# Feed-forward layers of a four-layer model: the high part of the activations from a second Gelu, all second weights split on GpSimd

## The chip, the cores and the metric

The kernel runs on one core of a Trainium2 chip. The metric is the device time of one execution in microseconds (us). Three runs of the kernel before took 1011.62, 1011.92 and 1013.49 us, a median of 1011.92.

## The reference

The model has four layers over x of 8 sequences of 128 tokens with 256 features, in fp32: a grouped cross attention, a non-local block, a decoder block with two cross attentions of 16 heads, and a block with a self and a cross attention. The last two end in a feed-forward part, and this is what the change touches:

```
h = gelu(h @ w_fc1 + b_fc1, approximate=False) @ w_fc2 + b_fc2
return x + h
...
ln_out = layernorm(x, ln3_s, ln3_b)
mlp_out = gelu(ln_out @ w1 + b1) @ w2 + b2
return x + mlp_out
```

In both, h is a layer norm of x, the hidden width is 1024, and the result is added to x. The second uses the tanh form of Gelu.

## The kernel before

The function `feed_forward` (L1712) is called twice, once as "ff2" for the third layer (its result goes to the next attention) and once as "ff3" for the last (its result is written out). I call the two calls ff2 and ff3.

Every product of two fp32 matrices is made of three products of rounded parts. A matrix is split into a high part, its value rounded to fp32r, and a low part, the difference. `split_product` (L82) issues low times high, high times low and high times high (L87 to L89), and leaves out low times low.

The 1024 tokens are handled in two halves of 512, and the hidden width in eight chunks of 128 columns (FC = 8). Chunk j = 0 to 7 is the first half of the tokens, j = 8 to 15 the second (NJ = 16). For each chunk TensorE makes six matmuls of 512 columns into one of four banks (L1783). It waits for the split of that chunk's first weights (L1781) and for the bank, by the count acted, of the chunk four back (L1782). ScalarE takes the Gelu of the bank with the bias into act_full, which has two buffers (L1812), after a wait for the low part of two chunks back (L1811). VectorE makes the high part by a cast (L1824) and the low part by a subtraction (L1826). After all 16 chunks TensorE makes the second layer: for each of eight sequences 24 matmuls of 256 columns (L1793), once all second weights are split (L1787) and the low parts of that half are there (L1790). VectorE adds each result to x (L1835), once GpSimd has added the bias b2 to x (L1766).

The first half's layer norm is ready when a call begins. The second half's is made inside it: VectorE's statistics and normalisation come first (L402 to L424), TensorE turns it at chunk AHEAD = 2 (L1778, L436), ScalarE evacuates it into two pieces, one for each 128 features, ahead of its Gelu of chunk 2 (L1806, L446), and VectorE splits these pieces into h_hi and h_lo (L458, L460), one behind chunk 2 and one behind chunk 4 (L1828). TensorE needs both before chunk 8 (L1774).

The weights: GpSimd splits the first weights, a chunk at a time, by a cast (L1753) and a subtraction (L1756). The second weights' high parts are casts of ScalarE, one ahead of each of its first eight Gelus (L1809), and GpSimd makes the low parts (L1762), then the additions of b2 (L1766), and in ff2 the power for the next layer's norm (L1769). All engines work through their instructions in the order written; the semaphores are the only ties. The sync engine loads the next layer's weights at the start of ff2 and writes the result in ff3.

Of the kernel before, what the change touches and what calls it, by code (L numbers as in the profile page):

```python
# [18 lines left out]
ACT = mybir.ActivationFunctionType  # L19
# [57 lines left out]
def f32_view(ap):  # L77

    return ap.bitcast(F32)


def split_product(pe, out, lhs, rhs, start, stop):  # L82

    n = len(lhs)
    for k in range(n):
        (lh, ll), (rh, rl) = lhs[k], rhs[k]
        pe.matmul(out, ll, rh, start=start and k == 0, stop=False)  # L87
        pe.matmul(out, lh, rl, start=False, stop=False)  # L88
        mm = pe.matmul(out, lh, rh, start=False, stop=stop and k == n - 1)  # L89
    return mm  # L90
# [1621 lines left out]
def feed_forward(env, name, gamma, beta, w1, w2, b1, b2, func, w_in=None, load_next=None, ahead=None,  # L1712
                 out=None):


    nc = env.nc
    F = w1.shape[2]
    FC = F // P
    with ExitStack() as stack:
        sb = env.scoped(stack)  # L1720
        w1_hi, w1_lo = sb(name + "_w1_hi", [P, KC, F], F32R), sb(name + "_w1_lo", [P, KC, F], F32R)
        w2_hi, w2_lo = sb(name + "_w2_hi", [P, FC, D], F32R), sb(name + "_w2_lo", [P, FC, D], F32R)
        with ExitStack() as first:


            norm = Norm(env, env.scoped(first), name + "_ln", gamma, beta, 1e-5, env.bank[6:8], halves=(1,))
        act_hi = sb(name + "_act_hi", [P, NHALF, FC, HALF], F32R)
        act_lo = sb(name + "_act_lo", [P, NHALF, FC, HALF], F32R)
        if ahead:

            ahead = Norm(env, sb, name + "_ahead", ahead[0], ahead[1], 1e-5, env.bank[0:2], like=norm,
                         halves=(0,))
        act_full = sb(name + "_act", [P, 2, HALF])
        w_hi_done, w_lo_done = env.sem(name + "_w_hi"), env.sem(name + "_w_lo")
        w2_hi_done = env.sem(name + "_w2_hi_done")
        b2_added = env.sem(name + "_b2")
        up, acted = env.sem(name + "_up"), env.sem(name + "_acted")
        hi_done, lo_done = env.sem(name + "_hi"), env.sem(name + "_lo")
        out_up, added = env.sem(name + "_out_up"), env.sem(name + "_added")
        stored = env.sem(name + "_stored")  # L1740
        NJ = FC * NHALF
        AHEAD = 2
        block = stack.enter_context(nc.Block())

        @block.gpsimd
        def _(pool):
            if w_in:
                pool.wait_ge(*w_in)

            count = 0  # L1750
            for f in range(FC):
                cols = slice(f * P, (f + 1) * P)
                pool.tensor_copy(w1_hi[:, :, cols], w1[:, :, cols]).then_inc(w_hi_done, 1)  # L1753
                count += 1
                pool.wait_ge(w_hi_done, count)
                pool.tensor_tensor(w1_lo[:, :, cols], w1[:, :, cols], f32_view(w1_hi[:, :, cols]), ALU.subtract)\  # L1756
                    .then_inc(w_lo_done, 1)
                if f == 1:
                    norm.pool_all(pool)
            for f in range(FC):  # L1760
                pool.wait_ge(w2_hi_done, f + 1)
                pool.tensor_tensor(w2_lo[:, f, :], w2[:, f, :], f32_view(w2_hi[:, f, :]), ALU.subtract)\  # L1762
                    .then_inc(w_lo_done, 1)
            pool.wait_ge(norm.normed, 4)
            for b in range(0, B, 2):
                pool.tensor_tensor(env.x[:, b:b + 2, :], env.x[:, b:b + 2, :],  # L1766
                                   b2[:, :].unsqueeze(1).to_broadcast([P, 2, D]), ALU.add).then_inc(b2_added, 1)
            if ahead:
                ahead.pool_all(pool)  # L1769

        @block.tensor
        def _(pe):
            for half in range(NHALF):
                norm.pe_wait(pe, half)  # L1774
                cols = slice(half * HALF, (half + 1) * HALF)
                for f in range(FC):
                    j = half * FC + f
                    if j == AHEAD:  # L1778
                        norm.pe_all(pe)
                    fs = slice(f * P, (f + 1) * P)  # L1780
                    pe.wait_ge(w_lo_done, f + 1)  # L1781
                    wait(pe, acted, j - 3)  # L1782
                    split_product(pe, env.bank[j % 4][:, :],  # L1783
                                  [(w1_hi[:, c, fs], w1_lo[:, c, fs]) for c in range(KC)],
                                  [(env.h_hi[:, c, cols], env.h_lo[:, c, cols]) for c in range(KC)], True, True)\
                        .then_inc(up, 1)
            pe.wait_ge(w_lo_done, 2 * FC)  # L1787
            for b in range(B):
                half, k = divmod(b, 4)
                pe.wait_ge(lo_done, FC * (half + 1))  # L1790
                wait(pe, added, b - 3)
                cols = slice(k * S, (k + 1) * S)
                split_product(pe, env.bank[4 + b % 4][:, 0:D],  # L1793
                              [(act_hi[:, half, f, cols], act_lo[:, half, f, cols]) for f in range(FC)],
                              [(w2_hi[:, f, :], w2_lo[:, f, :]) for f in range(FC)], True, True)\
                    .then_inc(out_up, 1)
                if ahead and b == 6:
                    ahead.pe_all(pe)

        @block.scalar  # L1800
        def _(act):
            if w_in:
                act.wait_ge(*w_in)
            for j in range(NJ):
                f = j % FC
                if j == AHEAD:  # L1806
                    norm.act_all(act)
                if j < FC:
                    act.activation(w2_hi[:, j, :], w2[:, j, :], ACT.Copy).then_inc(w2_hi_done, 1)  # L1809
                act.wait_ge(up, j + 1)  # L1810
                wait(act, lo_done, j - 1)  # L1811
                act.activation(act_full[:, j % 2, :], env.bank[j % 4][:, :], func, bias=b1[:, f:f + 1])\  # L1812
                    .then_inc(acted, 1)
            if ahead:
                ahead.act_all(act)

        @block.vector
        def _(dve):
            norm.dve_stats(dve, 1)
            norm.dve_normalise(dve, 1)  # L1820
            for j in range(NJ):
                half, f = divmod(j, FC)
                dve.wait_ge(acted, j + 1)
                dve.tensor_copy(act_hi[:, half, f, :], act_full[:, j % 2, :]).then_inc(hi_done, 1)  # L1824
                dve.wait_ge(hi_done, j + 1)
                dve.tensor_tensor(act_lo[:, half, f, :], act_full[:, j % 2, :],  # L1826
                                  f32_view(act_hi[:, half, f, :]), ALU.subtract).then_inc(lo_done, 1)
                if j in (AHEAD, AHEAD + 2):  # L1828
                    norm.dve_split(dve, 1, [(j - AHEAD) // 2])
            for b in range(B):  # L1830
                if ahead and b == B - 1:
                    ahead.dve_split(dve, 0)
                dve.wait_ge(b2_added, b // 2 + 1)
                dve.wait_ge(out_up, b + 1)  # L1834
                dve.tensor_tensor(env.x[:, b, :], env.bank[4 + b % 4][:, 0:D], env.x[:, b, :], ALU.add)\  # L1835
                    .then_inc(added, 1)
                if ahead and b == 3:
                    dve.wait_ge(added, 4)
                    ahead.dve_stats(dve, 0)
                    ahead.dve_normalise(dve, 0)  # L1840

        @block.sync
        def _(sp):
            if load_next:
                load_next(sp)
            if out is not None:
                for b in range(B):
                    sp.wait_ge(added, b + 1)
                    sp.dma_start(out[b], env.x[:, b, :]).then_inc(stored, 16)
                sp.wait_ge(stored, 16 * B)  # L1850
# [80 lines left out]
def wait(engine, sem, value):  # L1931

    if not isinstance(value, int) or value > 0:
        engine.wait_ge(sem, value)
# [642 lines left out]
```

## Time and profile before

| | |
|---|---|
| median of 3 runs | 1011.92 us |
| the profiled execution's own time | 1011.39 us |
| its span in the profile | 1009.6 us |
| mean granted clock of TensorE | 0.976 |
| busy: TensorE, VectorE, ScalarE, GpSimd | 935.8, 673.6, 523.3, 404.6 us |

The profile is of one execution. Its span lies 1.8 us under the time of that execution. A granted clock of 1 is 2.4 GHz. Times in the rows are counted from the start of the span. An engine's idle time before an instruction stands in brackets with what ended it. The ends of matmuls are modelled, so their starts are the better measure. In the names of engines PE is TensorE, PEld its loading of weights, DVE VectorE, ACT ScalarE, POOL GpSimd, SP the sync engine.

### The profile page before, as it was taken

The page shows a single profiled execution, that of the slowest core. Times are in us where ns is not written, and L with a number is a line of the kernel's source. Part 1 is how long each engine was busy: PE and PEld are TensorE (multiplying, and loading weights), DVE is VectorE, ACT ScalarE, POOL GpSimd, SP SyncE. Part 2 cuts the span into 40 slices and gives each one's busy share as a digit, 9 for nine tenths or more (in the row PEclk, how much of TensorE's full clock was granted, in tenths as well). Part 3 has the DMA queues.
Part 4 walks back from the last instruction along what each step waited for, and adds up shares of the span by engine and source line. Part 5 has one row for each costly group of instructions (what it writes and reads, how often), then busy time and mean ns, then how long its engine had stood idle before and what let it go on. Part 6 is the DMA issues. An engine that isn't in the chain of part 4 may idle for free. (4 is left out here: it accounts for less than half of the span.)

```text
span 1009.6 us, 22159 instructions
## 1 busy us (share of the span) xinstructions
PE 935.8 (93%) x7153; PEld 791.7 (78%) x7153; DVE 673.6 (67%) x2252; ACT 523.3 (52%) x1503; POOL 404.6 (40%) x469
## 2 busy tenths in 40 slices
PE   5989988999999999998999999999789889999788
PEld 5746667898989999877989999998568767776568
DVE  3277778556665566575566656657794899999692
ACT  2457755554445554435555454554341668888540
POOL 2188855211332133212023312300370897887570
PEclk9889999999999999999999999999899899999899
DMA  3340003001110011000111000000220000000001
GB/s 118 79 141 2 2 2 105 8 30 39 43 42 10 31 42 42 11 32 12 32 43 43 24 18 10 0 0 1 99 92 1 1 1 2 2 2 2 1 1 43
DMA packets 30582, 30.51 MB, mean 30 GB/s; under 512 B 2955, under 2 KB 29478, under 8 KB 30502
## 3 DMA queue, kind: packets, MB, share of 16 engines
q1 hardware_dynamic: 29158, 28.34, 9.1%
q10 hardware_dynamic: 1344, 1.15, 0.4%
q8 instruction: 45, 0.74, 0.3%
q14 instruction: 35, 0.29, 0.1%
HBM read 28.43 MB, written 1.05 MB: 29 GB/s over the span
## 5 line engine op out<-in xcount | busy, mean ns | idle before, releaser
L1558 ACT ACTIVATE la_probs<-bank,la_nmax 128x129 f32<-128x129 f32 x256 | 92.1, 365 | 225.1 <-DVE la_nmax L1645 225.1
L1655 DVE COPY la_probsT<-bank 128x256 f32<-128x256 f32 x128 | 53.9, 421 | 160.7 <-PE bank L1437 160.7
L1313 POOL CAST la_wo_hi<-la_wo_raw 128x512 fp32r<-128x512 f32 x16 | 9.8, 615 | 321.5 <-PE bank L89 321.3
L87 PE MATMUL bank<-la_wo_hi,la_o_lo 128*128 128x256 f32 x256 | 82.7, 323 | 1.2 <-DVE x L1676 1.2
L1450 PE MATMUL bank<-la_probsT,la_v 128*128 128x128 f32 x512 | 79.4, 278 | 3.2 <-DVE la_o_lo L1671 2.6
L1663 DVE TENSOR_SCALAR la_probs_n<-la_probs,la_rinv 128x129 f32<-128x129 f32 x256 | 78.0, 347 | 4.5
L1415 PE MATMUL bank<-la_kT,la_qT 128*128 128x130 f32 x512 | 79.2, 277 | 1.9 <-ACT la_qT L1541 1.0
L87 PE MATMUL bank<-la_w_hi,ctx_lo 128*128 128x256 f32 x256 | 72.5, 283 | 1.1 <-ACT la_v L1549 1.1
L1415 PEld LDWEIGHTS bank<-la_kT,la_qT 128*128 128x128 f32 x512 | 68.0, 190 | 6.5 <-issue 6.2
L1450 PEld LDWEIGHTS bank<-la_probsT,la_v 128*128 128x128 f32 x512 | 67.0, 191 | 7.2 <-issue 7.0
L88 PE MATMUL bank<-la_w_lo,ctx_hi 128*128 128x256 f32 x256 | 72.2, 282 | 0.0
L89 PE MATMUL bank<-la_w_hi,ctx_hi 128*128 128x256 f32 x256 | 72.1, 282 | 0.0
L88 PE MATMUL bank<-la_wo_lo,la_o_hi 128*128 128x256 f32 x256 | 72.0, 281 | 0.0
L89 PE MATMUL bank<-la_wo_hi,la_o_hi 128*128 128x256 f32 x256 | 71.9, 281 | 0.0
L863 POOL TENSOR_TENSOR a_masked<-a_nmax,a_masked 128x512 f32<-128x512 f32 x64 | 64.5, 1042 | 16.9 <-DVE a_nmax L1043 16.9
L1043 DVE CUSTOM_DVE_ANT_0 a_masked<-bank,mask 128x128 f32<-128x128 f32 x256 | 55.3, 287 | 17.3 <-PE bank L899 17.3
L2376 ACT ACTIVATE at_masked<-at_masked,at_nmax 128x128 f32<-128x128 f32 x192 | 61.3, 398 | 8.0 <-DVE at_nmax L2460 7.3
L1578 ACT ACTIVATE la_o_hi<-bank 128x256 fp32r<-128x256 f32 x128 | 49.6, 388 | 25.1 <-PE bank L1450 24.7
L87 PE MATMUL bank<-h_hi,la_w_lo 128*128 128x512 f32 x128 | 55.7, 435 | 5.0 <-DVE h_lo L460 2.2
L1671 DVE TENSOR_TENSOR la_o_lo<-bank,la_o_hi 128x256 fp32r<-128x256 f32 x128 | 54.1, 423 | 5.6 <-ACT la_o_hi L1578 4.4
L87 PE MATMUL bank<-ctx_hi,la_w_lo 128*128 128x512 f32 x128 | 56.0, 438 | 1.8 <-ACT la_ln_full L446 1.3
L1645 DVE TENSOR_REDUCE la_nmax<-bank 128x2 f32<-128x258 f32 x128 | 53.4, 417 | 6.1 <-PE bank L1415 5.8
(317 smaller groups left out, 2923.2 us busy)
## 6 DMA issues: line engine op xcount, KB each, us to landing
la_w_raw<-in_L_xattn_wq SPq DMA_DIRECT2D x16, 256.0 KB, 2.9
la_w_raw<-in_L_xattn_wk SPq DMA_DIRECT2D x16, 256.0 KB, 3.2
la_w_raw<-in_L_xattn_wv SPq DMA_DIRECT2D x16, 256.0 KB, 3.6
la_wo_raw<-in_L_xattn_wo SPq DMA_DIRECT2D x16, 256.0 KB, 2.7
L_xattn_w_fc<-in_L_xattn_w_fc SPq DMA_DIRECT2D x2, 1024.0 KB, 14.5
L_xattn_w<-in_L_xattn_w SPq DMA_DIRECT2D x2, 1024.0 KB, 9.5
ctx_tok<-in_ctx ACTq DMA_DIRECT2D x1, 1024.0 KB, 8.1
x<-in_x SPq DMA_DIRECT2D x1, 1024.0 KB, 7.3
```

The source lines that it names most:

```text
L87: pe.matmul(out, ll, rh, start=start and k == 0, stop=False)
L88: pe.matmul(out, lh, rl, start=False, stop=False)
L89: mm = pe.matmul(out, lh, rh, start=False, stop=stop and k == n - 1)
L863: pool.tensor_tensor(masked[:, g % NM, :, :], nmax[:, g % NM, :].unsqueeze(2).to_broadcast([P, 4, S]), masked[:, g % NM, :, :], ALU.subtra ...
L1043: ins = dve.tensor_tensor_reduce(masked[:, g % NM, h, :], SB[j][:, h * S:(h + 1) * S], mask[:, b, :], -1.0, HUGE, ALU.add, ALU.min, nmax[: ...
L1415: mm = pe.matmul(SB[b % 2][:, h * T:(h + 1) * T], qT[:, par, h, b * S:(b + 1) * S], kT[:, par, h, b, :], start=True, stop=True)
L1450: mm = pe.matmul(OB[:, h * S:(h + 1) * S], v[:, own, (b - LP) % B, h * K:(h + 1) * K], probsT[:, (b - LP) % 2, h * S:(h + 1) * S], start=T ...
L1558: ins = act.activation(probs[:, b % 2, h, 0:S + 1], SB[b % 2][:, h * T:h * T + S + 1], ACT.Exp, bias=nmax[:, b % 2, h:h + 1], accum_out=de ...
L1655: dve.tensor_copy(probsT[:, (b - LT) % 2, :], TB[:, 0:2 * S]).then_inc(turned_out, 1)
L1663: ins = dve.tensor_scalar(probs_n[:, b % 2, h, :], probs[:, b % 2, h, 0:S + 1], rinv[:, b % 2, h:h + 1], None, ALU.mult)
L1671: dve.tensor_tensor(o_lo[:, b % 2, :], OB[:, 0:2 * S], f32_view(o_hi[:, b % 2, :]), ALU.subtract).then_inc(o_lo_done, 1)
L2376: ins = act.activation(masked[:, g % NM, h, :], masked[:, g % NM, h, :], ACT.Identity, bias=nmax[:, g % NM, h:h + 1])
```

## The change

GpSimd makes the high parts of the second weights itself, by a cast ahead of each subtraction. ScalarE no longer does. ScalarE instead takes the Gelu of each bank twice: once written straight into act_hi, in fp32r, and once into act_full as before. VectorE's cast into act_hi is gone, with its semaphore; it only subtracts. VectorE splits the second half's two pieces of the norm behind chunks 1 and 2, instead of behind chunks 2 and 4. GpSimd starts its additions of b2 only when 14 of the 16 low parts are made.

```diff
--- before.py
+++ after.py
@@ -1735,7 +1735,7 @@
         w2_hi_done = env.sem(name + "_w2_hi_done")
         b2_added = env.sem(name + "_b2")
         up, acted = env.sem(name + "_up"), env.sem(name + "_acted")
-        hi_done, lo_done = env.sem(name + "_hi"), env.sem(name + "_lo")
+        lo_done = env.sem(name + "_lo")
         out_up, added = env.sem(name + "_out_up"), env.sem(name + "_added")
         stored = env.sem(name + "_stored")
         NJ = FC * NHALF
@@ -1758,10 +1758,12 @@
                 if f == 1:
                     norm.pool_all(pool)
             for f in range(FC):
+                pool.tensor_copy(w2_hi[:, f, :], w2[:, f, :]).then_inc(w2_hi_done, 1)
                 pool.wait_ge(w2_hi_done, f + 1)
                 pool.tensor_tensor(w2_lo[:, f, :], w2[:, f, :], f32_view(w2_hi[:, f, :]), ALU.subtract)\
                     .then_inc(w_lo_done, 1)
             pool.wait_ge(norm.normed, 4)
+            pool.wait_ge(lo_done, NJ - 2)
             for b in range(0, B, 2):
                 pool.tensor_tensor(env.x[:, b:b + 2, :], env.x[:, b:b + 2, :],
                                    b2[:, :].unsqueeze(1).to_broadcast([P, 2, D]), ALU.add).then_inc(b2_added, 1)
@@ -1805,9 +1807,8 @@
                 f = j % FC
                 if j == AHEAD:
                     norm.act_all(act)
-                if j < FC:
-                    act.activation(w2_hi[:, j, :], w2[:, j, :], ACT.Copy).then_inc(w2_hi_done, 1)
                 act.wait_ge(up, j + 1)
+                act.activation(act_hi[:, j // FC, f, :], env.bank[j % 4][:, :], func, bias=b1[:, f:f + 1])
                 wait(act, lo_done, j - 1)
                 act.activation(act_full[:, j % 2, :], env.bank[j % 4][:, :], func, bias=b1[:, f:f + 1])\
                     .then_inc(acted, 1)
@@ -1821,12 +1822,10 @@
             for j in range(NJ):
                 half, f = divmod(j, FC)
                 dve.wait_ge(acted, j + 1)
-                dve.tensor_copy(act_hi[:, half, f, :], act_full[:, j % 2, :]).then_inc(hi_done, 1)
-                dve.wait_ge(hi_done, j + 1)
                 dve.tensor_tensor(act_lo[:, half, f, :], act_full[:, j % 2, :],
                                   f32_view(act_hi[:, half, f, :]), ALU.subtract).then_inc(lo_done, 1)
-                if j in (AHEAD, AHEAD + 2):
-                    norm.dve_split(dve, 1, [(j - AHEAD) // 2])
+                if j in (AHEAD - 1, AHEAD):
+                    norm.dve_split(dve, 1, [j - AHEAD + 1])
             for b in range(B):
                 if ahead and b == B - 1:
                     ahead.dve_split(dve, 0)
```

## Rows read from the trace of the kernel before

**Rows 1.** The page, busy time of each engine (share, instructions).

```profile
PE 935.8 (93%) x7153; PEld 791.7 (78%) x7153; DVE 673.6 (67%) x2252; ACT 523.3 (52%) x1503; POOL 404.6 (40%) x469
```

**Rows 2.** Busy time in two stretches of ff2.

```profile
core 0: us, PE busy (x) PEld busy (x) DVE busy (x) ACT busy (x) POOL busy (x), PEclk, DMA share, GB/s
738.00:743.00 5.00, 1.53 (x6) 1.00 (x5) 4.93 (x6) 1.99 (x4) 5.00 (x5) 0.95 0.14 34
743.00:748.00 5.00, 5.00 (x17) 3.92 (x17) 4.93 (x5) 0.99 (x2) 5.00 (x5) 0.71 0.00 0
```

**Rows 3.** Waits of ff2 (total us, times, longest).

```profile
ACT ff_act L1812 <- DVE ff_act_lo L1826: 13.4, 10, 3.0
```

**Rows 4.** Timeline of TensorE in ff2 (start, us, engine, line).

```profile
731.91 0.40 PE L87 MATMUL bank<-h_hi,ff_w_lo 128*128 128x512 f32 x1
...
738.68 0.39 PE L89 MATMUL bank<-h_hi,ff_w_hi 128*128 128x512 f32 x1
...
742.54 0.79 PE L87 MATMUL bank<-h_hi,ff_w_lo 128*128 128x512 f32 x1 [3.47 <-DVE h_lo L460]
...
746.04 0.39 PE L89 MATMUL bank<-h_hi,ff_w_hi 128*128 128x512 f32 x1
...
755.94 0.28 PE L87 MATMUL bank<-ff_w_hi,ff_act_lo 128*128 128x256 f32 x1
```

**Rows 5.** Timeline of TensorE in ff3.

```profile
966.65 0.39 PE L89 MATMUL bank<-h_hi,ff_w_hi 128*128 128x512 f32 x1
...
970.74 0.50 PE L87 MATMUL bank<-h_hi,ff_w_lo 128*128 128x512 f32 x1 [3.70 <-DVE h_lo L460]
...
974.73 0.40 PE L88 MATMUL bank<-h_lo,ff_w_hi 128*128 128x512 f32 x1
...
983.74 0.28 PE L87 MATMUL bank<-ff_w_hi,ff_act_lo 128*128 128x256 f32 x1
```

**Rows 6.** Timeline of VectorE in ff2.

```profile
729.65 0.61 DVE L1824 CAST ff_act_hi<-ff_act 128x512 fp32r<-128x512 f32 x1
...
731.98 1.10 DVE L1826 TENSOR_TENSOR ff_act_lo<-ff_act,ff_act_hi 128x512 fp32r<-128x512 f32 x1
...
736.38 0.96 DVE L1824 CAST ff_act_hi<-ff_act 128x512 fp32r<-128x512 f32 x1
...
745.95 1.66 DVE L1826 TENSOR_TENSOR ff_act_lo<-ff_act,ff_act_hi 128x512 fp32r<-128x512 f32 x1
...
750.67 0.41 DVE L1824 CAST ff_act_hi<-ff_act 128x512 fp32r<-128x512 f32 x1
...
751.11 0.69 DVE L1826 TENSOR_TENSOR ff_act_lo<-ff_act,ff_act_hi 128x512 fp32r<-128x512 f32 x1
```

**Rows 7.** Timeline of ScalarE in ff2.

```profile
729.84 0.69 ACT L1812 ACTIVATE ff_act<-bank,cols 128x512 f32<-128x512 f32 x1 [0.90 <-PE bank L89]
...
730.43 1.44 ACT L446 ACTIVATE ff_ln_full<-bank,cols 128x512 f32<-128x512 f32 x2
```

**Rows 8.** Timeline of GpSimd in ff2; the last row is of ff3.

```profile
723.73 0.40 POOL L1753 CAST ff_w_hi<-L_xattn_w_fc 128x256 fp32r<-128x256 f32 x1 [8.79 <-POOLq L73]
...
724.21 0.73 POOL L1756 TENSOR_TENSOR ff_w_lo<-L_xattn_w_fc,ff_w_hi 128x256 fp32r<-128x256 f32 x1
...
724.87 0.40 POOL L1753 CAST ff_w_hi<-L_xattn_w_fc 128x256 fp32r<-128x256 f32 x1
...
730.80 0.86 POOL L1753 CAST ff_w_hi<-L_xattn_w_fc 128x256 fp32r<-128x256 f32 x1
...
732.48 0.86 POOL L1753 CAST ff_w_hi<-L_xattn_w_fc 128x256 fp32r<-128x256 f32 x1
...
735.86 8.08 POOL L1762 TENSOR_TENSOR ff_w_lo<-L_xattn_w_fc,ff_w_hi 128x256 fp32r<-128x256 f32 x8
...
743.91 6.29 POOL L1766 TENSOR_TENSOR x<-x,free_L_xattn_b_fc 128x512 f32<-128x512 f32 x4
...
963.18 8.10 POOL L1762 TENSOR_TENSOR ff_w_lo<-L_xattn_w,ff_w_hi 128x256 fp32r<-128x256 f32 x8
```

## Prediction

> **What bounds the kernel now.** I read the page first: TensorE is busy for 93% of the span, so a gain must come from TensorE's holes or from stretches where it runs slowly [rows 1]. The changed function runs twice, in the stretches 724 to 780 us (Gelu, called ff2) and 951 to 1007 us (tanh Gelu, ff3). The table of stretches shows TensorE busy for 1.53 of 5 us at 738 to 743 us, and at a mean granted clock of 0.71 in the next stretch [rows 2]. The hole ends with h_lo, the second half's split on VectorE, in both calls [rows 4, 5], and ScalarE's Gelus wait for act_lo of VectorE, 13.4 us in ff2 [rows 3]. The timeline of TensorE gives the sizes. At full clock 30 matmuls of the first layer start between 731.91 and 738.68 us, so one takes 6.77 / 29 = 0.2335 us and a chunk of six takes 1.40 us. The first half would hand over at 738.68 + 0.23 = 738.91 us, but TensorE resumes only at 742.54, and the second layer begins at 755.94 us [rows 4]. In ff3 the same three times are 966.88, 970.74 and 983.74 us [rows 5]. A half of the layer is 48 matmuls, 48 x 0.2335 = 11.21 us. The second half took 13.40 us in ff2 and 13.00 us in ff3. Part of the excess is the low level of the clock (1.2 GHz, matmuls 0.43 us apart) right after the hole: eight intervals from 742.54 to 746.04 us instead of 1.87 us is 1.63 us more [rows 4]; ten from 970.74 to 974.73 us instead of 2.34 us is 1.65 us more [rows 5]. The rest, 0.56 and 0.14 us, is a start after a late Gelu.
>
> VectorE is the cause. It works without a gap on pairs of a cast and a subtraction. Next to GpSimd's work the subtraction takes 1.10 us instead of 0.69, and the cast 0.61 to 0.96 us instead of 0.41 [rows 6, 2].
>
> **The change, part by part.**
>
> *Casts off VectorE, a second Gelu on ScalarE.* VectorE loses 16 casts in each call (0.41 us each alone, more beside GpSimd) [rows 6]. ScalarE gains 16 Gelus. One lasts 0.69 us, but the next instruction starts 0.59 us after it: 729.84 to 730.43 [rows 7]. A chunk then costs ScalarE 1.18 us against TensorE's 1.40 us, so it keeps pace. ScalarE also loses its eight casts of second weights. The rounded Gelu has the input and form of the other one; its output type is the only thing without a row for this function. Below 0.59 us nothing supports it, and the far end is the norm's evacuations, 1.44 us for two [rows 7], which would put ScalarE 0.04 us a chunk behind TensorE, some 1 us over both calls. I take 0.59. No table is added, since both calls of the function in a chunk are the same function.
>
> *The second half's chunks split earlier.* They now stand behind act_lo of chunks 1 and 2, instead of 2 and 4. In ff2 I follow it on the old times. The first act_lo starts at 729.65 as before, when the normalisation ends [rows 6]. Chunk 1 is up at 729.84; its two Gelus end at 731.12, which pushes the two evacuations of the norm by 0.59 us to 731.02 through 732.46 [rows 7]. From 731.15 VectorE does act_lo 1, split 0, act_lo 2, split 1: four subtractions at 1.10 and two casts at the worst 0.96 us are 6.3 us, to 737.5 at the latest [rows 6]. TensorE wants the half at 738.91. So 1.4 us are spare, and the hole disappears. The order in ff3 is the same, with the same chunk times. Behind this, act_lo 3 and following run a little late, and the Gelus wait for them through the two buffers of act_full; but TensorE has four banks ahead of it, and VectorE needs 1.10 us for each 1.40 us of TensorE, so it catches up.
>
> Without the hole the low clock has nothing to follow, so the second half runs at 0.2335 us. The saving is 755.94 - (738.91 + 11.21) = 5.8 us in ff2 [rows 4] and 983.74 - (966.88 + 11.21) = 5.7 us in ff3 [rows 5].
>
> *GpSimd splits all second weights.* It gains eight casts of 256 elements, between its eight subtractions, and TensorE needs all of them before the second layer (L1787). The nearest rows are its splits of first weights, of the same size: 1.14 us for a pair while VectorE makes statistics (723.73 to 724.87), 1.68 us with VectorE on its pairs throughout (730.80 to 732.48) [rows 8]. The second weights' subtractions alone took 8.08 us for eight beside VectorE, 1.01 us each; if the cast took as much, a pair would be 2.02 us. So the ends are 1.14 and 2.02 us. I take 1.68, the row in which both instructions are seen together. GpSimd begins at 735.86 us and ends at 735.86 + 8 x 1.68 = 749.3, just ahead of 750.12, when the second layer can begin. In ff3 it ends at 963.18 + 13.4 = 976.6 against 978.09 [rows 8, 5]. Cost nothing, but the cover is thin.
>
> *The new wait of GpSimd for lo_done.* The four additions of b2 now wait for act_lo of chunk 13, in ff2 at about 749.4 us; behind them stands only the ahead norm's power, wanted after four products of the second layer, from 761 us on. VectorE's first addition of x waits for the first of them. Beside VectorE's steady work they took 6.29 / 4 = 1.57 us each [rows 8], so the first is ready by 751.0 and all by 755.7, while the first product ends at about 752.9 (24 matmuls of half as many columns, 24 x 0.117 = 2.8 us). The other end is their half, the 1.01 us of a subtraction of 256 elements [rows 8], for a free port. At either end the cost is nothing, and act_lo 8 to 13 lose the 1.66 us that the additions used to cause [rows 6].
>
> *The rest.* The second layer, the ahead norm, the output and their DMAs hang on TensorE and keep their distances. Sum: 5.8 + 5.7 = 11.5 us. The profiled execution took 1011.39 us for its span of 1009.6; it would become 999.9. The median of the runs is 1011.92, 0.5 above it, so I forecast **1000.4 us**.
>
> **What a rule would say.** Two things sharing a port show in the rows: GpSimd's additions and VectorE's pairs advance in step, one of each [rows 8, 6]. Yet at 730.80 to 732.48 GpSimd's cast and subtraction (0.40 and 0.73 alone, sum 1.13) and VectorE's pair (0.41 and 0.69) all fit into 1.68 us, so they are not wholly apart. The Trainium skill, page SBUF — State Buffer, section Who interferes with whom, speaks of a lock for the whole instruction, and counts a subtraction with two SBUF inputs as contending with reads of GpSimd. Taken at full durations this is rival two; the trace agrees only in part, 1.68 and not 1.13 + 1.10 = 2.23 us.
>
> **The rivals.**
>
> 1. *GpSimd's split becomes the last wait.* At 2.02 us a pair the weights are ready at 752.0 and 979.3 us, 1.9 and 1.2 us late: 1000.4 + 3.1 = 1003.5 us. For it: the margin of 0.8 us in ff2. Against: VectorE's 16 casts are gone, so GpSimd should lose less than in the row used.
> 2. *The two engines exclude each other wholly.* Durations alone then add up: 1.14 us a pair plus one subtraction of 0.69 us in each 1.40 us gives 1.14 / (1 - 0.69 / 1.40) = 2.25 us, or 18.0 us for eight. The weights come at 753.9 and 981.2, 3.8 and 3.1 us late: 1007.3 us. Against it stands the 1.68 us just told.
> 3. *Slower: GpSimd starves at L1787.* If each of its instructions took the 1.57 us of its additions [rows 8], a pair would be 3.14 us and eight 25.1 us, so 761.0 and 988.3 us, 10.9 and 10.2 late: 1000.4 + 21.1 = 1021.5 us. It decides from (755.94 - 735.86) / 8 = 2.5 us a pair on; there the gain is all given back. Against: those additions cover 512 elements, not 256.
> 4. *The clock dips anyway.* If its low stretch belonged to the time and not to the hole, 1.63 + 1.65 us would stay: 1003.7 us. Against: it follows both holes at once [rows 4, 5], and other places of the same layer run through.
>
> That the change doesn't do what it says is hardly possible in time: the casts are out of VectorE's list and the waits are plain.
>
> **How the numbers follow.** The forecast case has 0.70, rival 1 0.15, rival 4 0.04, rival 2 0.05, rival 3 0.03, and a split that just gives the gain back (2.5 us a pair) 0.03. A measurement here can tell about 0.2%, 2 us. Faster: 0.70 + 0.15 + 0.04 + 0.05 = 0.94. Same: 0.03. Slower: 0.03. The range runs from 999.2 (the forecast less 1.2 us, for splits of first weights that come sooner and a clock that rises sooner at the start of a call) to 1003.8, which takes in rivals 1 and 4 and holds some 0.85.
>
> **What would show it.** Right: no wait of TensorE for h_lo at the middle of either call; granted clock 1.00 from the ninth chunk on; the second layer of ff2 begins 18.2 us after chunk 3, against 24.0 now; ScalarE 0.59 us from Gelu to Gelu within a chunk; GpSimd's last w_lo ahead of the second layer. Wrong: a wait of TensorE for GpSimd's w_lo before the second layer (rivals 1 to 3), for acted (a Gelu above 0.7 us from start to start), or again for h_lo, if VectorE's casts beside GpSimd take more than 1.5 us each.

## The result and the profile after

The changed kernel took 1004.08 us (median of 5 runs, 1003.3 to 1006.15), against 1013.49 us for the kernel before on the same chip (5 runs, 1011.62 to 1017.12). The ratio is 0.9908, with a 95% interval from 0.9881 to 0.9935, so the change is worth 0.65 to 1.2%. The forecast was 1000.4 us, in a range that ended at 1003.8. The time lies 0.3 us outside it. The two calls together behave almost as forecast, and the fault lies in the level from which the forecast was counted.

The page of the changed kernel answers to [rows 1]:

```profile
span 1001.6 us, 22134 instructions
PE 937.0 (94%) x7153; PEld 792.6 (79%) x7153; DVE 652.8 (65%) x2220; ACT 535.6 (53%) x1519; POOL 415.7 (42%) x485
```

The span is 8.0 us shorter than before. The middle of ff2, to be read against [rows 2]:

```profile
core 0: us, PE busy (x) PEld busy (x) DVE busy (x) ACT busy (x) POOL busy (x), PEclk, DMA share, GB/s
743.00:748.00 5.00, 5.00 (x23) 4.03 (x22) 3.77 (x5) 4.87 (x10) 4.84 (x6) 1.00 0.01 3
748.00:753.00 5.00, 5.00 (x23) 3.98 (x23) 2.92 (x4) 4.46 (x9) 4.76 (x7) 1.00 0.00 0
```

TensorE has no hole, the granted clock is 1.00, and VectorE has time to spare. The last split of the second half on VectorE, and TensorE's first matmul of that half (ff2, then ff3):

```profile
739.89 0.77 DVE L460 TENSOR_TENSOR h_lo<-ff_ln_full,h_hi 128x512 fp32r<-128x512 f32 x1
742.93 0.39 PE L87 MATMUL bank<-h_hi,ff_w_lo 128*128 128x512 f32 x1
...
960.48 0.77 DVE L460 TENSOR_TENSOR h_lo<-ff_ln_full,h_hi 128x512 fp32r<-128x512 f32 x1
964.23 0.39 PE L87 MATMUL bank<-h_hi,ff_w_lo 128*128 128x512 f32 x1
```

The split is done 2.3 us ahead of TensorE in ff2 and 3.0 us in ff3. TensorE's timeline gives the ends of the two calls, to be read against [rows 4] and [rows 5] (first matmul, last matmul of the first layer, first of the second layer; ff2, then ff3):

```profile
728.54 0.80 PE L87 MATMUL bank<-h_hi,ff_w_lo 128*128 128x512 f32 x1 [3.57 <-POOL ff_w_lo L1756]
...
753.89 0.40 PE L89 MATMUL bank<-h_hi,ff_w_hi 128*128 128x512 f32 x1
754.25 0.38 PE L87 MATMUL bank<-ff_w_hi,ff_act_lo 128*128 128x256 f32 x1
...
950.37 0.50 PE L87 MATMUL bank<-h_hi,ff_w_lo 128*128 128x512 f32 x1 [2.08 <-POOL ff_w_lo L1756]
...
975.65 0.39 PE L87 MATMUL bank<-ff_w_hi,ff_act_lo 128*128 128x256 f32 x1
```

I measure a call from its first matmul to the first of its second layer. ff2 went from 755.94 - 724.99 = 30.95 us to 25.71, ff3 from 31.38 to 25.28. That is 5.2 and 6.1 us, 11.3 in all, where 5.8 and 5.7, 11.5 in all, were forecast. But ff2 begins at 728.54 us instead of 724.99, in code that the change does not touch. So 3.5 us were lost ahead of it, and the span shows 8.0 us.

The stretch where they were lost, between the two attentions of the third layer, first in the profile of before that the prediction used, then in that of after:

```profile
446.00:450.00 4.00, 3.39 (x24) 2.78 (x23) 1.76 (x4) 1.72 (x3) 0.00 (x0) 1.00 0.00 0
450.00:457.00 7.00, 5.57 (x26) 4.04 (x25) 5.81 (x17) 1.38 (x2) 3.44 (x6) 1.00 0.01 2
```

```profile
446.00:450.00 4.00, 3.97 (x17) 3.02 (x17) 0.42 (x1) 1.72 (x3) 0.00 (x0) 0.59 0.00 0
450.00:457.00 7.00, 6.43 (x17) 4.81 (x18) 4.95 (x16) 0.66 (x1) 1.32 (x2) 0.50 0.00 0
```

The granted clock is 1.00 in the one and 0.59 and 0.50 (the low level, 1.2 GHz) in the other, for the same stretch of the program. TensorE is busy for longer and gets through 34 matmuls instead of 50.

In ScalarE's timeline of ff2 the two Gelus of a chunk start 0.58 us apart, as [rows 7] promised. The load of Gelu's table now stands behind the wait for the first bank:

```profile
731.55 1.28 ACT L1811 ACT_TABLE_LOAD   x1 [9.23 <-PE bank L89]
732.85 0.69 ACT L1811 ACTIVATE ff_act_hi<-bank,cols 128x512 fp32r<-128x512 f32 x1
733.43 0.68 ACT L1813 ACTIVATE ff_act<-bank,cols 128x512 f32<-128x512 f32 x1
```

GpSimd's timeline of ff2, to be read against [rows 8]:

```profile
739.52 0.59 POOL L1761 CAST ff_w_hi<-L_xattn_w_fc 128x256 fp32r<-128x256 f32 x1
740.19 1.06 POOL L1763 TENSOR_TENSOR ff_w_lo<-L_xattn_w_fc,ff_w_hi 128x256 fp32r<-128x256 f32 x1
...
753.13 1.07 POOL L1763 TENSOR_TENSOR ff_w_lo<-L_xattn_w_fc,ff_w_hi 128x256 fp32r<-128x256 f32 x1
754.17 5.93 POOL L1768 TENSOR_TENSOR x<-x,free_L_xattn_b_fc 128x512 f32<-128x512 f32 x4
```

Eight pairs took 754.17 - 739.52 = 14.65 us, 1.83 us each, against 1.68 assumed. They end just as TensorE wants the last of them. A matmul of the first layer takes 0.23 us, so TensorE could have begun at 753.89 + 0.23 = 754.12 and began at 754.25: 0.13 us. In the expectation of e8 I put this wait at 0.8 us, from a timeline that ended before the last four matmuls. It is 0.13 us in ff2, and about 0.2 us in ff3.

### The profile page after: what moved, and what is told of

Same layout as the page of the kernel before. It is cut to its first block and busy times, and to the rows that moved or that the text cites. A ratio compares the mean times of both kernels' runs of the same rounds, so it can differ in the third digit from the quotient of the medians.

```text
span 1001.6 us, 22134 instructions
## 1 busy us (share of the span) xinstructions
PE 937.0 (94%) x7153; PEld 792.6 (79%) x7153; DVE 652.8 (65%) x2220; ACT 535.6 (53%) x1519; POOL 415.7 (42%) x485
## 5 line engine op out<-in xcount | busy, mean ns | idle before, releaser
L1578 ACT ACTIVATE la_o_hi<-bank 128x256 fp32r<-128x256 f32 x128 | 49.5, 387 | 25.2 <-PE bank L1450 24.8
```

## The experiments

There are fourteen profiles. In the table "ahead" is the time to ff2's first matmul, "between" from ff2's second layer to ff3's first matmul, and "rest" the span less both calls.

| profile | ahead | ff2 | between | ff3 | both calls | rest | span |
|---|---|---|---|---|---|---|---|
| before (used for the prediction) | 724.99 | 30.95 | 196.42 | 31.38 | 62.33 | 947.3 | 1009.6 |
| e5, the same kernel | 728.34 | 30.95 | 194.07 | 30.94 | 61.89 | 948.3 | 1010.2 |
| e12, the same kernel | 730.85 | 30.95 | 196.36 | 30.98 | 61.93 | 953.1 | 1015.0 |
| changed | 728.54 | 25.71 | 196.12 | 25.28 | 50.99 | 950.6 | 1001.6 |
| e1, the same kernel | 729.86 | 25.72 | 195.87 | 25.71 | 51.43 | 951.6 | 1003.0 |
| e6, the same kernel | 727.60 | 25.57 | 199.18 | 25.25 | 50.82 | 952.7 | 1003.5 |
| e2, ScalarE's wait gone | 727.25 | 25.45 | 195.85 | 25.24 | 50.69 | 949.0 | 999.7 |
| e3, late splits | 729.71 | 26.61 | 193.82 | 26.17 | 52.78 | 949.3 | 1002.1 |
| e4, early splits alone | 729.36 | 30.75 | 196.34 | 30.78 | 61.53 | 951.6 | 1013.1 |
| e7, second Gelu, casts left | 727.25 | 25.01 | 195.32 | 25.69 | 50.70 | 948.4 | 999.1 |
| e8, four casts on ScalarE | 728.56 | 25.61 | 195.96 | 25.77 | 51.38 | 950.3 | 1001.7 |
| e9, casts on GpSimd alone | 727.90 | 28.04 | 194.11 | 27.87 | 55.91 | 947.9 | 1003.8 |
| e10, b2 without its wait | 730.19 | 25.56 | 196.40 | 25.23 | 50.79 | 952.5 | 1003.3 |
| e11, three Gelus a chunk | 729.12 | 29.88 | 193.78 | 27.52 | 57.40 | 948.8 | 1006.2 |

**e1, e5, e6 and e12: both kernels again.** No edit.

> The changed kernel as it is, once more. In its profile the two calls gave back 5.2 us (ff2) and 6.1 us (ff3), but the unchanged stages ahead of ff2 were 3.6 us longer than in the profile of before, with TensorE's clock at its low level from 447 to 457 us. Theory (that stretch belongs to the single execution): ff2's first matmul comes at 725 to 726 us in this profile, the low stretch at 447 us is gone, and the execution takes about 1000 us; the median of the rounds lies between 1000 and 1004. Rival (the change causes it in every execution): ff2's first matmul is at 728 to 729 us again, the low stretch stands at 447 us again, and the times keep to 1003 to 1006 us.

> The kernel before, one more profile. In the profile that the prediction used, ff2 began at 725.0 us and no low clock stood between 60 and 720 us; in four later profiles, one of them of a kernel whose change lies wholly inside the two calls, ff2 began at 727.3 to 729.9 us, with a low clock near 450 us. Theory (chance of the execution): this profile is about as likely to have the low clock near 450 us as not; if it has, ff2 begins at 727 to 730 us and the execution takes 1013 to 1016 us. Rival (the changes inside the calls bring it): the kernel before never has it, ff2 begins at 725 us, 1011 to 1013 us.

> The changed kernel, a third profile. Both theories of the stretch near 450 us are asked again: by chance, some profile of the changed kernel has ff2 at 725 to 727 us; if the change brings it, it is at 728 to 730 us a third time. From ff2's first matmul to its second layer I expect 25.7 us, in ff3 25.3 to 25.7.

> The kernel before, a third profile, for the spread of its stages. From the first matmul to the second layer I expect 30.9 us in ff2 and 30.9 to 31.4 us in ff3, as in the two others. Theory (the low clock near 450 us comes by chance, with about half the executions or more having it): ff2 begins anywhere from 725 to 730 us, and the stage between the calls (second layer of ff2 to first matmul of ff3) takes 194 to 199 us.

e1 took 1002.25 us (6 runs, 1000.01 to 1004.71), 0.9885 of the kernel before (0.9863 to 0.9907). The time spoke for the theory, but its profile had the low stretch again, with ff2 at 729.86 us, as the rival had it. e6 (one run, 1005.33 us) began ff2 at 727.60 us, between the two. e5 (one run) settled it: the kernel before has the stretch too, as its rows show.

```profile
446.00:450.00 4.00, 3.81 (x17) 2.86 (x15) 0.58 (x2) 1.74 (x3) 0.00 (x0) 0.53 0.00 0
450.00:457.00 7.00, 6.58 (x18) 4.98 (x19) 4.94 (x16) 0.69 (x1) 1.47 (x2) 0.53 0.00 0
```

Its ff2 begins at 728.34 us, and that of e12 (one run, 1016.80 us) at 730.85, just beyond the expected 725 to 730. e5 took 1011.96 us, less than the 1013 to 1016 expected with the low stretch. Twelve of the fourteen profiles have a low clock somewhere between 446 and 459 us. Only the one used for the prediction and that of e7, which has the new code in both calls, have 1.00 throughout. So the stretch comes without the change, and can be missing with it. It is not the only one: in the stage between the calls, e3, e5, e9 and e11 have the full clock throughout and take 193.8 to 194.1 us, and the ten others have low stretches and take 195.3 to 199.2. The rest of the kernel takes 947.3 to 953.1 us over the fourteen profiles. The one that the prediction counted from has the shortest of them. The three profiles of the kernel before have a mean of 949.6 us, and the three of the changed kernel 951.6, within that spread. The calls, by contrast, repeat: 61.9 to 62.3 us before, and 50.8 to 51.4 after. What varies in them after the change is mostly the clock at the start of a call: the first 48 matmuls take 13.83 to 14.51 us in the six calls of its three profiles (to the start of the next), and the second 48 always 10.96 or 10.97 (first start to last).

**e2: ScalarE's wait for the weights removed.**

```diff
         def _(act):
-            if w_in:
-                act.wait_ge(*w_in)
             for j in range(NJ):
```

> The changed kernel without ScalarE's wait for the loads of ff2's weights, which it no longer reads. In the changed kernel's ff2 the table load of Gelu starts only after the first bank is up (1.28 us, so the first Gelu is 1.3 us late); in ff3, which has no such wait, it starts with the call. Theory: the load moves ahead and the first Gelu follows the bank at once, 1.3 us earlier, but TensorE waits for no Gelu there, so the second layer begins 25.0 to 25.8 us after the first matmul, as with the changed kernel (25.7), and the time stays within 0.5 us of it. Rival: the late Gelus push the norm's split and through it GpSimd and TensorE; then ff2 is 0.8 to 1.3 us shorter.

1003.04 us (6 runs, 998.9 to 1005.08), ratio 0.9895 (0.9869 to 0.9921). The load moved to the start of the call, and the first Gelu came with its bank:

```profile
725.98 1.28 ACT L1809 ACT_TABLE_LOAD   x1 [4.94 <-PEq L73]
730.22 0.69 ACT L1809 ACTIVATE ff_act_hi<-bank,cols 128x512 fp32r<-128x512 f32 x1 [2.96 <-PE bank L89]
```

The Gelu starts 2.97 us after the first matmul instead of 4.31. ff2 took 25.45 us, 0.3 less than with the changed kernel in the first profile and 0.1 less than in e6. The time cannot be told from it. The theory held.

**e3: the splits late again.** ScalarE now writes act_hi itself, over memory that the norm's pieces still hold. With late splits it therefore has to wait for them, and the edit adds two such waits.

```diff
                 act.wait_ge(up, j + 1)
+                if j in (5, 7):
+                    act.wait_ge(norm.h_ready, (j - 3) // 2)
...
-                if j in (AHEAD - 1, AHEAD):
-                    norm.dve_split(dve, 1, [j - AHEAD + 1])
+                if j in (AHEAD, AHEAD + 2):
+                    norm.dve_split(dve, 1, [(j - AHEAD) // 2])
```

> The changed kernel with the second half's splits back behind act_lo of chunks 2 and 4 (ScalarE's rounded Gelus of chunks 5 and 7 wait for the two splits, which share memory with their output). Theory (VectorE's freed time, not the order, removes the hole): h_lo is ready 2 us later than in the changed kernel, still within 0.5 us of TensorE's want, so the hole is below 0.5 us and the time is within 1 us of the changed kernel. Rival (the order matters): a hole of 1.5 us or more and a low clock behind it in both calls, 3 us or more slower than the changed kernel.

1004.31 us (6 runs, 1003.04 to 1005.52), ratio 0.991 (0.9888 to 0.9931). TensorE's waits for the second half, in ff2 and in ff3:

```profile
745.02 0.50 PE L87 MATMUL bank<-h_hi,ff_w_lo 128*128 128x512 f32 x1 [1.35 <-DVE h_lo L460]
...
965.00 0.50 PE L87 MATMUL bank<-h_hi,ff_w_lo 128*128 128x512 f32 x1 [0.87 <-DVE h_lo L460]
```

The holes fell between the two theories: 1.35 and 0.87 us, with no low clock behind them. They cost 52.78 - 50.99 = 1.8 us in the calls. The whole time doesn't show that. The two added waits are not what makes the hole of ff2: VectorE has no gap from act_lo of chunk 2 at 738.96 us to the end of the second split at 744.96. So the early order is worth about 2 us once the casts are gone.

**e4: the early splits alone, in the kernel before.** The edit is that of the change to `dve_split`.

> The kernel before with the earlier splits alone (behind chunks 1 and 2). Theory (VectorE's amount of work bounds the stage): the hole for h_lo shrinks from 3.5 us to under 0.5 us, but TensorE then waits for banks, since VectorE still needs 2 us a chunk; the second layer of ff2 begins no more than 1.5 us earlier than the 30.95 us of before, and the kernel gains 0 to 3 us over both calls. Rival (the order alone was the fault): the second layer begins 5 us earlier in each call and the kernel gains 9 us or more.

1013.36 us (12 runs), ratio 0.9998 (0.9976 to 1.002): no difference. TensorE's wait moved, as the theory had it. The waits of ff2:

```profile
ACT ff_act L1812 <- DVE ff_act_lo L1826: 14.5, 12, 3.1
PE bank L87 <- ACT ff_act L1812: 4.3, 5, 1.5
```

TensorE no longer waits for h_lo but 4.3 us for banks, since VectorE's work for a chunk takes 2.0 us or more either way. The calls gained 0.4 us.

**e7: the second Gelu with the early splits.** The casts of second weights stay on ScalarE and b2 does not wait. The early splits stay, for the reason told at e3, so this experiment doesn't part them from the second Gelu.

```diff
-                pool.tensor_copy(w2_hi[:, f, :], w2[:, f, :]).then_inc(w2_hi_done, 1)
...
-            pool.wait_ge(lo_done, NJ - 2)
...
+                if j < FC:
+                    act.activation(w2_hi[:, j, :], w2[:, j, :], ACT.Copy).then_inc(w2_hi_done, 1)
                 act.wait_ge(up, j + 1)
```

> The changed kernel with the second weights' casts back on ScalarE, one ahead of each of its first eight pairs of Gelus, and without GpSimd's new wait for lo_done. Theory (the cast taken off VectorE is the whole gain, GpSimd's extra casts only cost): ScalarE needs 1.55 us for each of chunks 2 to 7, 0.15 more than TensorE, which four banks hide; GpSimd is done with the weights 5 us ahead; the second layer begins 24.8 to 25.2 us after the first matmul in both calls, 0.2 to 0.8 us earlier than in the changed kernel, and the kernel is 0.5 to 1.5 us faster than it. Rival (ScalarE becomes the bound without the casts moved): waits of TensorE for acted in the first half, 26.5 us or more, slower than the changed kernel by 1 us or more.

1002.83 us (6 runs, 998.88 to 1008.06), ratio 0.9892 (0.9864 to 0.992). The calls took 50.70 us: as good as the changed kernel, without GpSimd's casts. TensorE waits for nobody in them beyond the first weights. ff2's 25.01 us are the shortest of all, and most of that is the clock. From 3 to 6 us after the first matmul it stood at 0.91, where the changed kernel had 0.68, and the first 48 matmuls took 13.81 us against 14.39. ff3 took 25.69 us, above the expected 25.2, and the time isn't clear of the changed kernel's.

**e8: four casts on ScalarE ahead of the first bank.**

```diff
+            for f in range(4):
+                act.activation(w2_hi[:, f, :], w2[:, f, :], ACT.Copy).then_inc(w2_hi_done, 1)
             for j in range(NJ):
...
-                pool.tensor_copy(w2_hi[:, f, :], w2[:, f, :]).then_inc(w2_hi_done, 1)
+                if f >= 4:
+                    pool.tensor_copy(w2_hi[:, f, :], w2[:, f, :]).then_inc(w2_hi_done, 1)
```

> The changed kernel with the casts of the first four second weights on ScalarE at the start of the call, where it waits 4 to 9 us for the first bank, and the other four on GpSimd. Theory (GpSimd's split is what TensorE waits for last, 0.8 us in ff2 and 0.2 in ff3): GpSimd ends 2.5 us earlier, the wait goes, the second layer begins 24.9 us after the first matmul in ff2 and 24.9 to 25.1 in ff3; 0.5 to 1.5 us faster than the changed kernel. Rival (the wait for GpSimd only covers another one, such as the last Gelus): 25.6 us as with the changed kernel.

1005.11 us (6 runs, 1003.62 to 1007.34), ratio 0.9914 (0.9894 to 0.9933). TensorE's wait for GpSimd ahead of the second layer is gone, but ff2 took 25.61 us and ff3 25.77, where the low clock at the start made the first 48 matmuls 14.57 us against 13.86. With the wait at 0.13 us, there was hardly anything to win. The expectation of 24.9 us rested on my wrong 0.8.

**e9: the casts on GpSimd alone, in the kernel before.**

```diff
             for f in range(FC):
+                pool.tensor_copy(w2_hi[:, f, :], w2[:, f, :]).then_inc(w2_hi_done, 1)
                 pool.wait_ge(w2_hi_done, f + 1)
...
-                if j < FC:
-                    act.activation(w2_hi[:, j, :], w2[:, j, :], ACT.Copy).then_inc(w2_hi_done, 1)
```

> The kernel before with the second weights' casts moved from ScalarE to GpSimd and nothing else. Theory (this part gives TensorE nothing by itself): GpSimd and VectorE advance in step, a pair of GpSimd takes 1.7 to 2.0 us, so the weights are ready 14 to 16 us after their start and before the second layer begins; VectorE is still the bound, h_lo's hole of 3 to 4 us stays; the second layer begins 30.3 to 31.0 us after the first matmul in both calls (30.9 and 31.4 before), and the time is within 1.5 us of the kernel before. Rival (the added casts hold back VectorE's split): the hole grows above 4.5 us and the kernel is 1 us or more slower in each call.

1009.34 us (8 runs, 1005.5 to 1012.2), ratio 0.9955 (0.9935 to 0.9975). Theory and rival both fell: it is faster by itself, by 6.0 us in the calls (55.91 against 61.9). TensorE's second half begins at these two (ff2, then ff3):

```profile
744.63 0.50 PE L87 MATMUL bank<-h_hi,ff_w_lo 128*128 128x512 f32 x1 [2.11 <-DVE h_lo L460]
...
966.61 0.50 PE L87 MATMUL bank<-h_hi,ff_w_lo 128*128 128x512 f32 x1 [2.58 <-DVE h_lo L460]
```

VectorE and then GpSimd in ff2:

```profile
744.50 0.61 DVE L1823 CAST ff_act_hi<-ff_act 128x512 fp32r<-128x512 f32 x1
745.15 1.11 DVE L1825 TENSOR_TENSOR ff_act_lo<-ff_act,ff_act_hi 128x512 fp32r<-128x512 f32 x1
746.18 0.61 DVE L1823 CAST ff_act_hi<-ff_act 128x512 fp32r<-128x512 f32 x1
```

```profile
743.98 0.85 POOL L1761 CAST ff_w_hi<-L_xattn_w_fc 128x256 fp32r<-128x256 f32 x1
744.91 0.79 POOL L1763 TENSOR_TENSOR ff_w_lo<-L_xattn_w_fc,ff_w_hi 128x256 fp32r<-128x256 f32 x1
745.65 0.86 POOL L1761 CAST ff_w_hi<-L_xattn_w_fc 128x256 fp32r<-128x256 f32 x1
...
752.41 6.31 POOL L1767 TENSOR_TENSOR x<-x,free_L_xattn_b_fc 128x512 f32<-128x512 f32 x4
```

The two engines start in turn, one instruction each. VectorE in the kernel before, to be read against [rows 6] and [rows 8], first beside GpSimd's subtractions alone, then beside its additions of b2:

```profile
738.40 0.95 DVE L1824 CAST ff_act_hi<-ff_act 128x512 fp32r<-128x512 f32 x1
...
744.41 1.50 DVE L1824 CAST ff_act_hi<-ff_act 128x512 fp32r<-128x512 f32 x1
...
747.53 1.51 DVE L1824 CAST ff_act_hi<-ff_act 128x512 fp32r<-128x512 f32 x1
```

With a cast in every other turn of GpSimd, VectorE's pair takes 746.18 - 744.50 = 1.68 us instead of 738.40 - 736.38 = 2.0. Beside the additions it takes 747.53 - 744.41 = 3.1 us, and these now come at 752.4 us, 24.5 us after the first matmul instead of 18.9. So VectorE meets fewer of them. The hole for h_lo shrank to 2.1 and 2.6 us. ScalarE loses its casts as well, but in the kernel before it waits for VectorE [rows 3], so that isn't the gain.

Most of the 6.0 us lie behind the hole. The second 48 matmuls take 11.07 and 11.08 us, first start to last, where they take 13.18 and 13.17 in e5, so 4.2 us are theirs: the low clock and a late Gelu, both gone. All six holes in the three profiles of the kernel before (3.1 to 3.7 us) have the low clock behind them, from 1.2 us after TensorE resumes at the latest. The four holes of e3 and e9 (0.9 to 2.6 us) have 1.00 behind them. So a shorter hole gave back more than its own length. No run separates the shorter pair from the later additions.

**e10: b2 without the new wait.** The edit takes out `pool.wait_ge(lo_done, NJ - 2)`.

> The changed kernel without GpSimd's new wait for 14 low parts ahead of the additions of b2. In the changed kernel's ff2 the wait ends at 753.5 us and the split of the weights at 754.2, so it should do nothing: the additions begin where they did, 25.5 us after the first matmul, and the second layer begins 25.2 to 25.8 us after it in both calls. Rival (the wait spares VectorE): without it act_lo is slowed and the second layer begins 1 us or more later.

One run, 1005.12 us. The additions begin at 755.65 us, 25.46 us after the first matmul (25.63 with the wait), and the calls took 50.79 us. The wait does nothing in this order. GpSimd's split of the weights is late once more, and by more, since here the first 48 matmuls took only 13.85 us:

```profile
755.00 0.40 PE L89 MATMUL bank<-h_hi,ff_w_hi 128*128 128x512 f32 x1
755.75 0.38 PE L87 MATMUL bank<-ff_w_hi,ff_act_lo 128*128 128x256 f32 x1 [0.35 <-POOL ff_w_lo L1763]
```

TensorE could have begun at 755.23 us, so it lost 0.5 us.

**e11: the rounded Gelu made twice.**

```diff
-                act.activation(act_hi[:, j // FC, f, :], env.bank[j % 4][:, :], func, bias=b1[:, f:f + 1])
+                act.activation(act_hi[:, j // FC, f, :], env.bank[j % 4][:, :], func, bias=b1[:, f:f + 1])\
+                    .then_inc(twice, 1)
+                act.wait_ge(twice, j + 1)
+                act.activation(act_hi[:, j // FC, f, :], env.bank[j % 4][:, :], func, bias=b1[:, f:f + 1])
```

> The changed kernel with the rounded Gelu of every chunk made twice, the second one after the end of the first, so that ScalarE needs 0.7 + 0.1 + 0.59 + 0.59 = 2.0 us a chunk against TensorE's 1.40. It measures the margin that ScalarE has. Theory (ScalarE at 1.18 us a chunk has 0.2 us to spare and becomes the bound beyond 1.40): TensorE waits for acted in both calls, the second layer begins 28.5 to 30 us after the first matmul, the kernel is 6 to 9 us slower than the changed one. Rival (the banks hide ScalarE altogether, so that its cost never mattered): under 26.5 us in both calls.

One run, 1007.86 us. ScalarE took 1.88 us a chunk, TensorE waited for its Gelus, and the calls took 29.88 and 27.52 us: ff2 within what the theory gave, ff3 1 us below it, the sum 6.4 us above the changed kernel. So ScalarE's load counts once it passes TensorE's 1.40 us. The whole kernel lost less, as its rest was 1.8 us shorter.

## Why the prediction was right and wrong

- *VectorE's casts and the hole.* Right. h_lo was ready 2.3 and 3.0 us ahead of TensorE's want, and the low clock behind the hole went with it. e7 shows that this part with the early splits gives the whole gain in the calls (50.70 us), e4 that the order alone gives next to nothing, and e3 that it is worth about 2 us on top of the rest.
- *ScalarE at 0.59 us a Gelu.* Right, 0.58. e11 shows the bound at work. That Gelu's table load would move behind the first bank was not foreseen: the first act_lo came 5.6 us after the first matmul in ff2, not 4.7. In e2, with the load ahead, it came after 4.7. The spare time took that up, and e2 puts the cost at 0.3 us or less.
- *GpSimd's casts.* A pair took 1.83 us in ff2 and (975.56 - 961.79) / 8 = 1.72 in ff3, against 1.68; TensorE lost 0.13 and 0.2 us, and 0.5 in ff2 of e10. So "Cost nothing" was wrong by that little, and one of the prediction's signs of being wrong did show. In ff2 GpSimd ended 25.6 us after the first matmul, where 24.3 were forecast. It cost so little in the first profile because TensorE itself was 0.5 us later than forecast, by a longer low clock at the start. That the casts would only cost, as the expectations of e7 and e9 had it, was wrong of the part by itself (e9), but changed nothing in the sum, since e7 without them is as fast.
- *Whole exclusion of VectorE and GpSimd (rival 2).* Not borne out: 1.83 us a pair and not 2.25. The two engines alternate, but a cast and a subtraction of each, 2.23 us alone, again fitted into 1.68 us (e9). The Trainium skill, page SBUF — State Buffer, section Who interferes with whom, has a lock for the whole instruction. The trace agrees with that in the alternation and not in the full durations.
- *The sum for the calls.* 11.5 us forecast, 11.3 measured in the first pair of profiles, 11.0 between the means of three profiles of each kernel (62.05 and 51.08). That the first pair comes so near is in part luck: 0.6 us too few in ff2 and 0.4 too many in ff3, both mostly from the clock at the start of a call, cancel. The ratios 0.9908 and 0.9885 give 9.3 and 11.6 us for the whole kernel; the interval of the first, 6.6 to 12.1 us, holds the forecast.
- *The step that failed* is the base: under "The rest", all else is to "keep their distances", and the saving is taken from one profiled execution and a median of three runs, 1011.92 us. With the result the kernel before had a median of 1013.49 us, and later 1012.73, 1013.74 and 1014.88. The rest of the kernel varies by 5.8 us between executions of the same instructions, above all by where the clock goes low. Counted by the starts of the same matmuls, the profiles keep within 0.3 us of their distances to the one used from 76 to 436 us; between 436 and 465 us, where the low stretch lies, twelve of them fall behind it by 1.2 to 3.7 us more. The profile used has the shortest rest of fourteen. Its 947.3 us plus 51.0 for the calls gives a span of 998.3 us, and the changed kernel's own profiles had 950.6 to 952.7. The range took in no term for it: 1.2 us below the forecast and 3.4 above, all of it for the calls. The miss itself hangs on the same scatter: in e1 the changed kernel had a median of 1002.25 us, inside the range.

The clock of the unchanged part differed in executions of either kernel. What decides it in a given execution stays open.

## What to carry to other kernels

A saving on the chain is read well from one profile, but the level from which it is counted isn't: take several profiles, compare the granted clock of the unchanged stages first, and give the range a term for them. Where several cuts relieve the same engine their gains don't add. Against the mean of 62.05 us, e7 (which holds the order of e4) gave 11.4 us in the calls, e9 6.1 and e4 0.5, and all together gave 11.0: with e7 alone TensorE already waits for nobody. Where two engines take turns, as VectorE and GpSimd do here (a pair in 1.68, 2.0 or 3.1 us by what stands beside it), the other's order of work is part of your cost.

## What was not expected of the hardware

- The same instructions between 446 and 457 us ran at a granted clock of 1.00 in one execution of the kernel before and at 0.53 in another, with ff2 3.4 us later.
- Adding eight casts to GpSimd made VectorE faster beside it: 1.68 us a pair instead of 2.0.
- The low clock stood behind every hole of 3.1 to 3.7 us in the middle of a call and behind none of 0.9 to 2.6 us, and a call with a hole shorter by 1.0 us was 3 us shorter (e9 against e5).
- A table load of 1.28 us can stand behind a semaphore wait of its engine, 9.2 us after the engine fell idle. Without the one needless wait ahead of it, it came at the start.
